# A decoder's opening on eight cores: digit comparisons against a table, counts placed earlier, clears and loads moved to other engines

## The diff under test

VectorE builds a table of the digits 0 to 7 (one memset and three doublings) in the tile of the masks, and the digit comparisons become `tensor_tensor` with it, eight digits at a time; a second copy of the low digits, lowered by 32, is made for the upper half of the 64 values. Four rounds of the counts stand in slot 10, ahead of the turning of x1; the other four stay in slot 13, and the order of the one-hot pieces on VectorE follows. Three of the four clears of query stacks move from GpSimd to ScalarE; the DMA issues of the output bias and of the four gate tensors move from ScalarE to SyncE, behind the key and value weights; the addition of 1 to the gate's exponential moves from VectorE to ScalarE. TensorE gets 12 matmuls with unread results ahead of its first wait and 6 ahead of y.

```diff
--- before.py
+++ after.py
@@ -36,9 +36,11 @@
 CP = T // (2 * HI)
 CR = PAIRS // CP
 
-COUNTS = (range(0, 1), range(1, 4), range(4, CR))
+COUNTS = (range(0, 4), range(4, CR))
 BOTH = 2
 HALF_TILE = PAIRS // 2 // BOTH
+TOGETHER, DIGITS = 8, LO // 2
+OPENING_SPARE = (12, 6)
 GPC = P // (HD * HG)
 STACK = 3 * HD + 2
 EPS = 1e-5
@@ -247,6 +249,7 @@
             hi_i = early_sb("hi_i", [P, PAIRS], I32)
             lo_b = early_sb("lo_b", [P, PAIRS], BF16)
             hi_b = early_sb("hi_b", [P, PAIRS], BF16)
+            up_b = lo_i[:, :].bitcast(BF16)[:, 0:PAIRS]
         q_late = [sb(f"q_stack{n}", [P, HG, T], F32R) for n in range(2, NG)]
         x1 = sb("x1", [P, NT, D])
         x1T = sb("x1T", [P, DC, T])
@@ -263,6 +266,7 @@
                   keep["room"][:, :].bitcast(BF16).rearrange("p (b v q) -> p b v q", b=BOTH, v=LO)]
         cntT = sb("cntT", [P, NT, T], BF16)
         mask = sb("mask", [P, NT, T], BF16)
+        digit_table = mask[:, :, :].rearrange("p t q -> p (t q)").rearrange("p (v q) -> p v q", v=DIGITS)
         mx = sb("mx", [P, NT, NH])
         later = [w[:, 1, :, :].rearrange("p e h -> p (e h)") for w in wqkv]
         room = [x[:, n * T:(n + 1) * T] for x in later for n in range(E_ * 3 * FW // T)]
@@ -352,7 +356,6 @@
         PART_DMAS, MAX_DMAS = 16 * 3, 16 * 2
         stacked = {k: [signal(f"{k}_stacked{g}", PART_DMAS) for g in range(NG)] for k in "qk"}
         k_cleared = sem("k_stacks_cleared")
-        q_cleared = sem("q_stacks_cleared")
         mhi_ready = signal("max_hi_ready", NG)
         mstacked = [signal(f"max_stacked{g}", MAX_DMAS) for g in range(NG)]
         probs_ready = signal("probs_ready", weighed_before(NH * NT))
@@ -375,6 +378,12 @@
         sim_floored = sem("sim_floored")
         sim_root = sem("sim_root")
         gate_exp = sem("gate_exp")
+        bout_in = sem("output_bias_in")
+        gate_opened = sem("gate_opened")
+        q_early_cleared = sem("q_early_stacks_cleared")
+        q_third_cleared = sem("q_third_stack_cleared")
+        q_fourth_cleared = sem("q_fourth_stack_cleared")
+        digits_made = sem("digit_table_made")
         pre_steps = Steps(sem("front_pre_steps"))
         att_steps = Steps(sem("front_att_steps"))
         SLOTS = NG * NT
@@ -414,8 +423,7 @@
                     eng.wait_ge(done.full, done.at(b))
 
         row_loads = [(gamma[:, :], a["L0_attn_gamma"]),
-                     (beta[:, :], a["L0_attn_beta"]),
-                     (out_row[:, :], a["L0_attn_bout"].partition_broadcast(P))]
+                     (beta[:, :], a["L0_attn_beta"])]
         out_loads = [(wcT[:, :], a["L0_attn_WCT"]),
                      (woutT, a["L0_attn_WoutT"].rearrange("(k p) n -> p k n", p=P))]
         kv_loads = [(wdT[:, :, :], a["L0_xattn_W_kv_downT"].rearrange("(k p) n -> p k n", p=P)),
@@ -453,6 +461,9 @@
                 sp.dma_start(ctxT[:, :, :], a["ctxT"].rearrange("(c p) t -> p c t", p=P)).then_inc(ctxT_in, 16)
                 for dst, src in kv_loads:
                     sp.dma_start(dst, src).then_inc(kv_in, 16)
+                sp.dma_start(out_row[:, :], a["L0_attn_bout"].partition_broadcast(P)).then_inc(bout_in, 16)
+                for dst, src in gate_loads:
+                    sp.dma_start(dst, src).then_inc(gates_in, 16)
                 for dst, src in late_loads:
                     sp.dma_start(dst, src).then_inc(late_in, 16)
 
@@ -485,7 +496,8 @@
                 f = plan[(k + "T", c)]
                 sp.wait_ge(f.read, f.at(b))
                 if k == "q":
-                    sp.wait_ge(q_cleared, g + 1)
+                    cleared = (q_early_cleared, q_early_cleared, q_third_cleared, q_fourth_cleared)[g]
+                    sp.wait_ge(cleared, 2 if g < 2 else 1)
                 rows = slice((g % GPC) * HG * HD, (g % GPC + 1) * HG * HD)
                 parts = (hi_part, lo_part, hi_part) if k == "k" else (hi_part, hi_part, lo_part)
                 for j, part in enumerate(parts):
@@ -556,15 +568,10 @@
                             pool.tensor_tensor(x[:, :, :], x[:, :, :],
                                                out_row[:, :].unsqueeze(1).broadcast_to([P, NT, D]), ALU.add)\
                                 .then_inc(xd_ready.sem, 1)
-                            for g in range(2):
-                                pool.memset(q_stacks[g][:, :, :].bitcast(F32), 0.0).then_inc(q_cleared, 1)
-
-                    pool.wait_ge(x1_ready.sem, x1_ready.at(n, 1))
-                    pool.memset(q_stacks[2][:, :, :].bitcast(F32), 0.0).then_inc(q_cleared, 1)
                     pool.wait_ge(hot_ready.sem, hot_ready.at(n, 2))
                     f = plan[("v", DC - 1)]
                     pool.wait_ge(f.read, f.at(n))
-                    pool.memset(q_stacks[3][:, :, :].bitcast(F32), 0.0).then_inc(q_cleared, 1)
+                    pool.memset(q_stacks[3][:, :, :].bitcast(F32), 0.0).then_inc(q_fourth_cleared, 1)
                 yield
 
             def start(n, b):
@@ -601,8 +608,6 @@
                 act.dma_start(d_row[:, :], a["L0_attn_D"].partition_broadcast(P)).then_inc(d_in, 16)
                 for dst, src in row_loads:
                     act.dma_start(dst, src).then_inc(row_in, 16)
-                for dst, src in gate_loads:
-                    act.dma_start(dst, src).then_inc(gates_in, 16)
             act.wait_ge(gate_w_in, 16)
             act.activation(decay[:, :], gate_pack[0:SS, 2 * DC * SS + 1:2 * DC * SS + 2], ACT.Exp).then_inc(w_ready, 1)
             act.mul(neg_bg[:, :], gate_pack[:, 2 * DC * SS:2 * DC * SS + 1], -1.0).then_inc(w_ready, 1)
@@ -637,36 +642,45 @@
                     f = plan["gate"]
                     act.wait_ge(f.full, f.at(n))
                     act.activation(gate_e, f.ap[:, 0:HT], ACT.Exp, bias=neg_bg[:, :], scale=-1.0).then_inc(f.read, 1)
+                    act.wait_ge(f.read, f.at(n))
+                    act.activation(gate_d, gate_e, ACT.Copy, bias=1.0).then_inc(gate_opened, 1)
                     act.wait_ge(wc_in, 16 * len(out_loads))
                     act.wait_ge(row_in, 16 * len(row_loads))
                     for c in range(DC):
                         act.mul(woutT_g[:, c, :], woutT[:, c, :], gamma[:, c:c + 1]).then_inc(w_ready, 1)
-                    act.wait_ge(gates_in, 16 * len(gate_loads))
-                    for k in range(2):
-                        act.activation(gate_sig[k][:, :], gate_sig[k][:, :], ACT.Exp, scale=-1.0).then_inc(gate_exp, 1)
+                    act.wait_ge(consts, CONSTS)
+                    for g in range(2):
+                        clear_stack(g, q_early_cleared)
                 if slot == 7:
                     copy_out(n, "cT", cT[:, :])
                     for c in range(DC):
                         chunk_high(n, c, "k")
                 if slot == 8:
                     features(n, "hnT", ft)
+                    act.wait_ge(gates_in, 16 * len(gate_loads))
+                    for k in range(2):
+                        act.activation(gate_sig[k][:, :], gate_sig[k][:, :], ACT.Exp, scale=-1.0).then_inc(gate_exp, 1)
                 if slot == 10:
                     for c in range(DC):
                         f = plan[("v", c)]
                         act.wait_ge(f.full, f.at(n))
                         act.copy(v1[:, 2 * c:2 * c + 2, :, 0:HD],
                                  f.ap[:, :].rearrange("p (i h d) -> p i h d", i=2, h=NH)).then_inc(f.read, 1)
+                    counted(n, COUNTS[0])
                 if slot == 11:
                     features(n, "x1T", x1T)
-                    counted(n, COUNTS[0])
+                    clear_stack(2, q_third_cleared)
                 if slot == 12:
                     for c in range(DC):
                         chunk_high(n, c, "q")
                 if slot == 13:
-                    for rounds in COUNTS[1:]:
-                        counted(n, rounds)
+                    counted(n, COUNTS[1])
                     make_logs(n)
                 yield
+
+            def clear_stack(g, cleared):
+                act.activation(q_stacks[g][:, :, :].rearrange("p h t -> p (h t)"),
+                               ones_sq[:, 0:1].broadcast_to([P, HG * T]), ACT.Copy, scale=0.0).then_inc(cleared, 1)
 
             def make_logs(n):
                 act.wait_ge(consts, CONSTS)
@@ -765,7 +779,7 @@
 
             def output_row():
                 dve.wait_ge(row_full, 1)
-                dve.wait_ge(row_in, 16 * len(row_loads))
+                dve.wait_ge(bout_in, 16)
                 dve.tensor_tensor(out_row[:, :], banks[0].ap[:, 0:D], out_row[:, :], ALU.add).then_inc(out_row_ready, 1)
 
             def expert_squares():
@@ -828,13 +842,23 @@
 
             def one_hot(half, digits):
                 cols = slice(half * PAIRS // 2, (half + 1) * PAIRS // 2)
-                digit = lo_b[:, cols].rearrange("p (b q) -> p b q", b=BOTH)
-                for v in digits:
```

(74 more changed lines are left out.)

## The program it belongs to

```python
# block 1: a gated state-space layer
gate = sigmoid(x @ Wg + bg); u = gate * (x @ WB)
states = scan(lambda state, u_t: A * state + u_t, u)        # A = exp(A_log)
y = states @ WC.T + D * x
hn = layernorm(y + x) * gamma + beta
x = layernorm(x + hn @ Wout.T + bout)                        # this is x1 in the kernel

# block 2: attention of each query to 64 indexed rows of the context, with repeats
q = (x @ W_q.T).reshape(b, nq, H, HD)
c_sel = (ctx @ W_kv_down.T)[batch, indices]
k, v = split(c_sel @ W_kv_up.T)
attn = softmax(q . k * SCALE over the 64 indices)
x = layernorm(x + (attn . v) @ W_out.T)
# blocks 3 to 6: experts, circuit attention, memory, feed-forward
```

## Where the time went without the edit

| | |
|---|---|
| median of 3 executions | 377.21 us (376.1 to 378.4) |
| profiled execution, its own time | 377.41 us |
| its span, slowest core (core 1) | 375.6 us |
| spans of the eight cores | 368.5 to 375.6 us |
| busy: PE, DVE, ACT, POOL | 309.3, 281.2, 158.4, 89.5 us |
| granted TensorE clock, mean of core 1 | 0.891 |
| first 10 us: PE busy | 0.00 us |
| product of beta and Wout (L1106), start and length | 18.27, 2.05 us, after 3.92 us of waiting for the DMA of Wout |
| output products (L1071, 16 of them), start and length | 33.18, 3.69 us |
| turning of the masks (L1153), start | 68.13 us |
| first score matmul (L1184), start | 69.75 us |

### Profiler output for the unedited kernel

How to read it: one execution, slowest core, us unless ns; L and a number is a source line. 1 busy time by engine, 2 the same in 40 slices (tenths; PEclk the granted TensorE clock), 3 DMA queues, 4 the chain that set the end, 5 groups by cost and what they waited for, 6 DMA issues and landing times. The chain is left out here.

```text
span 375.6 us, 5172 instructions; the slowest of 8 cores (368.5 to 375.6 us)
## 1 busy us (share of the span) xinstructions
PE 309.3 (82%) x1686; PEld 223.8 (60%) x1686; DVE 281.2 (75%) x850; ACT 158.4 (42%) x311; POOL 89.5 (24%) x103
## 2 busy tenths in 40 slices
PE   0488199789999988976999999999996595879982
PEld 0245159435656544444999945899996475735631
DVE  5199974578988874794895668887998887787572
ACT  0203136924755677504132343585755122186400
POOL 8307115270000000013157546210000202160020
PEclk9959757555999999997899999999999875899998
DMA  5714809700040400006034662300000000000000
GB/s 115 216 34 73 95 3 126 156 0 2 2 114 0 115 0 3 2 0 206 20 97 128 158 146 59 112 2 0 3 2 0 0 1 2 0 0 2 0 1 30
DMA packets 24915, 19.01 MB, mean 51 GB/s; under 512 B 6616, under 2 KB 22552, under 8 KB 24888
## 3 DMA queue, kind: packets, MB, share of 16 engines
q1 hardware_dynamic: 23336, 18.25, 21.1%
q10 hardware_dynamic: 1552, 0.42, 0.9%
HBM read 15.13 MB, written 0.26 MB: 41 GB/s over the span
## 5 line engine op out<-in xcount | busy, mean ns | idle before, releaser
L936 DVE CUSTOM_DVE_ANT_0 bank<-bank,mask 128x512 f32<-128x512 f32 x64 | 43.3, 706 | 7.3 <-PE bank L1184 7.0
L1184 PE MATMUL bank<-k_stack,q_stack 128*128 128x512 f32 x64 | 31.6, 540 | 2.2 <-DVE mx L936 2.2
L1203 PE MATMUL bank<-q_stack,k_stack 128*128 128x512 f32 x64 | 26.6, 435 | 1.3 <-ACT e L739 0.9
L959 DVE SCALAR_TENSOR_TENSOR probs<-e,cntT 128x512 f32<-128x512 f32 x30 | 20.3, 686 | 9.0 <-ACT e L739 8.9
L1978 PE MATMUL bank<-wqkv_high,e_nT_high 128*128 128x384 f32 x64 | 22.7, 355 | 0.5 <-DVE e_nT_low L1688 0.5
L1519 POOL TENSOR_TENSOR e_w_low<-room,e_w_high 128x1024 fp32r<-128x1024 f32 x8 | 19.1, 2397 | 16.4 <-ACT e_w_high L1603 16.4
L2394 POOL TENSOR_TENSOR m_rstd<-m_ve,m_neg_half 128x2 f32<-128x2 f32 (+1 forms) x9 | 7.6, 843 | 64.5 <-DVE m_ve L2550 41.9
L739 ACT ACTIVATE e<-bank 128x512 f32<-128x512 f32 x30 | 17.7, 598 | 11.9 <-PE bank L1203 11.7
L734 ACT ACTIVATE probs<-bank 128x512 f32<-128x512 f32 x34 | 20.1, 597 | 5.8 <-PE bank L1203 4.8
L575 POOL TENSOR_TENSOR rstd<-ve,neg_half 128x4 f32<-128x4 f32 x2 | 2.1, 1056 | 85.5 <-DVE ve L807 85.5
L1184 PEld LDWEIGHTS bank<-k_stack,q_stack 128*128 128x128 f32 x64 | 14.3, 232 | 13.4 <-DVE mx L936 10.2
(11 more groups left out here) (397 smaller groups left out, 861.0 us busy)
## 6 DMA issues: line engine op xcount, KB each, us to landing
room<-in_L_ffn_w_dram SPq DMA_DIRECT2D x8, 512.0 KB, 4.4
q_stack<-wqkv_high SPq DMA_DIRECT2D x12, 128.0 KB, 5.4
k_stack<-wqkv_high SPq DMA_DIRECT2D x8, 128.0 KB, 5.7
room<-in_L_ffn_k_proj_dram SPq DMA_DIRECT2D x2, 512.0 KB, 5.1
m_fw_raw<-in_L_ffn_o_proj_dram SPq DMA_DIRECT2D x1, 1024.0 KB, 6.3
m_fw_raw<-in_L_attn_w2T_dram SPq DMA_DIRECT2D x1, 1024.0 KB, 5.4
ft<-in_xT_dram SPq DMA_DIRECT2D x1, 512.0 KB, 9.5
x<-in_x_dram SPq DMA_DIRECT2D x1, 512.0 KB, 11.5
```

Of the source, the lines that this page charges most:

```text
L936: dve.tensor_tensor_reduce(f.ap[:, :], f.ap[:, :], mask[:, i, :], 1.0, TINY, ALU.add, ALU.max, mx[:, i, hd:hd + 1]).then_inc(f.read, 1)
L959: dve.scalar_tensor_tensor(out=probs[:, k % (2 * HG), :], in0=e[:, weighed_before(k) % AHEAD, :], scalar=1.0, in1=cntT[:, t, :], op0=ALU.m ...
L1184: pe.matmul(f.ap[:, :], q_stacks[g][:, hd % HG, i * P:(i + 1) * P], k_stacks[g // 2][:, hd % HG, :], start=True, stop=True).then_inc(f.ful ...
L1203: pe.matmul(f.ap[:, :], k_stacks[g // 2][:, n, t * P:(t + 1) * P], q_stacks[g][:, n, :], start=not logged, stop=True).then_inc(f.full, 1)
```

## Forecast, written ahead of the run

The prediction took the opening as one chain through changing engines, from gate to scores. It summed 1.5 + 3 - 1 + 6.4 = 9.9 us, less 1 us for clears and digits: 368.3 us, range 364.5 to 372.5.

## Measured

The kernel now needs 2.6% less time.

The changed kernel takes 368.54 us, the median of 4 executions (364.91 to 369.46), against 377.8 us for the kernel before (376.1 to 382.12, 4 executions); the ratio is 0.9738, 95% interval 0.9697 to 0.978. The forecast was 368.3 us. In some executions of a kernel the cores of a die run at a lower granted clock and take some per cent longer: the ratios here leave these executions out, the medians of all executions do not, and a run that had too few others has no ratio.

A forecast was written before the change was run, and what follows sets the result against it.

The forecast's parts named there:

- table comparison of 1024 elements: Digit comparisons on VectorE: 0.65 us against 0.88 for eight single ones, assuming twice the f32 sums' rate; seven last 4.5 us.
- slowness of the 40 comparisons: VectorE's comparisons before the change: 0.18 us each beside GpSimd's clears, until 41.07 us; without clears 0.11 each.
- 6.4 us: Time leaving the path behind x1's turning: the single round of counts there and the three behind the queries.
- overhang of about 1 us: Four rounds of counts, 5.78 us, fill TensorE's wait and run about 1 us past x1.
- wait of 7.65 us: TensorE's wait ahead of x1's turning, which four rounds of counts were to fill.
- y was to start 1.5 us earlier: Opening: scan could end about 4 us earlier, but TensorE needs Wout and runs 6 unread matmuls; y from 21.64 us.
- ScalarE's table load at 15.16 us: Start of the opening: the gate waits for ScalarE, which issues DMAs until 15.16 us and only then loads its table.
- 1 us taken off for clears and digits: Deduction from the 9.9 us sum: 1 us for ScalarE's clears and the second half's digits.
- VectorE term: x1 gains 3 us more as table comparisons free VectorE near the output products' end; turning near 42.5 instead of 47.04 us.
- counts term: Four rounds move into TensorE's wait: 6.4 us leave the path, against about 1 us of overhang past x1.

## Review

### Why the prediction came out right, and which of its terms did not

**What made the kernel faster.** The kernel went from 377.8 to 368.5 us (ratio 0.9738, 0.9697 to 0.978). The median core reaches the experts 9.2 us earlier, and 7.6 of these were gained by the start of the attention masks (64.46 to 56.83 us): 1.5 ahead of hn, and 5.9 from hn to the masks (38.68 to 32.78 us). The 5.9 have two causes, which runs separated: VectorE reaches the first output sum earlier, and TensorE does four rounds of the counts in its wait for x1. With the counts alone put back behind x1 the stretch takes 34.90 us, so the rest of the change is worth 3.8 us by itself; with everything but the place of the counts undone it takes 35.23 us, so the place is worth 3.45 us by itself, and that kernel takes 372.7 us beside 377.5 us for the kernel before. The two shares overlap by 1.3 us: whichever comes second adds only 2.1 us (counts) or 2.45 us (VectorE), as both draw on TensorE's wait for x1. On VectorE, from hn to the first output sum the cores take 12.74 us with the digits compared one at a time beside GpSimd's clears, 9.58 us with the same comparisons and no clears beside them, and 8.07 us with the table, with or without clears beside it.

**VectorE, right in mechanism and size.** The prediction said that a table comparison of 1024 elements takes 0.65 us where eight single ones take 0.88, and that the output sums, and x1 with them, would come 3 us earlier in relation to hn. The trace shows 0.62 us, and 11.11 us from hn to the sum before against 8.07 after; x1 kept 2.6 of the 3.0 us (15.73 to 13.10 us from hn). "VectorE: DVE Perf Modes" of the Trainium skill, section "What auto-detection actually checks", has a `tensor_tensor` on 16-bit tensors reaching the mode with two elements a cycle; 1024 elements in 0.62 us, against 512 f32 elements in 0.65 us, agree.

**The clears, right before and idle after.** The prediction laid the slowness of the 40 comparisons (0.18 instead of 0.11 us) to GpSimd's clears. Shown: 56 single comparisons take 8.96 us with the clears beside them and 5.80 us without. It is a halt and not a slower rate: in the kernel before, VectorE finishes no comparison between 33.7 us and the end of the second clear at 37.19 us, and then starts one every 0.10 us. But the table alone cures this: with the clears back on GpSimd the table comparisons keep 0.62 us and the kernel takes 367.56 us (ratio 0.9716, 0.9665 to 0.9768). The two parts of the change remove one cost, and one of them was enough. "SBUF — State Buffer" of the Trainium skill, section "Who interferes with whom", has `tensor_scalar` in its two-port modes fully blocked for the length of a GpSimd instruction that was issued first, and `tensor_tensor` with two inputs in SBUF in contention only with GpSimd's reads; both agree with these numbers, as a clear only writes.

**The counts, the term that was too large.** The prediction let 6.4 us leave the path behind x1's turning, for an overhang of about 1 us: 5.4 us net. On the median core 5.6 us left it (turning to masks 21.5 to 15.9 us) and the overhang is 2.1 us (x1 to its turning 1.43 to 3.51 us): 3.5 us net. The overhang of 1 us is what the wait of 7.65 us leaves when x1 comes 3 us earlier and the counts take 5.78 us. The counts took 6.2 to 6.3 us. And where the output products ran into a stretch at 1.2 GHz (5.1 to 5.4 us on four cores, 3.7 before), they took room from the wait: with the counts put back behind x1 it was 3.3 to 3.6 us on such cores and 5.0 on the others. (The 7.65 us themselves are core 1's; on three of the eight cores before, the wait was 5.2 to 5.5 us.) So the overhang was 2.5 to 2.6 us on the four cores with slow output products and 1.0 to 1.7 us on the four others. Of the 6.4 us, 5.6 left: the three rounds behind the queries gave 4.3 us, and the single round of 1.75 us ahead of them only 1.3, since it had covered the copy of x1T, for which TensorE now waits 0.72 us.

**The gate, the loads and the unread matmuls.** y was to start 1.5 us earlier; by the median it is 0.7 us, and hn is 1.5 us earlier. The moved DMA issues give this: hn starts at 23.5 to 24.9 us in the five kernels that issue them from SyncE, one of them without the unread matmuls, and at 25.5 to 26.4 us in the three that issue them from ScalarE (the kernel before, the changed one with the issues back, and the one with all but the counts' place undone). The row that the forecast went by, ScalarE's table load at 15.16 us, is that of the slowest core; over the eight cores this load starts between 8.58 and 15.16 us, median 10.7. With the five DMA issues back on ScalarE the load moves from 2.7 to 11.9 us and hn by 1.0 us, but by the median the masks start at the same time (56.84 against 56.83 us). Without the 18 unread matmuls y's products take 3.75 instead of 1.99 us, and the masks again start at the same time over all cores (56.78 us), while the output products stay at 3.7 us on every core. For the typical core, neither part alone buys anything at the masks that these runs can show. What the moved issues do change is the latest core. With the issues on ScalarE the latest of the eight scans starts at 20.36, 18.78 and 19.90 us, with them on SyncE at 16.2 to 16.6 us. A core that was late there stayed late: these three start their masks 4.3, 3.2 and 2.8 us behind the median, where the latest core of the other five kernels is 1.0 to 2.6 us behind. How much of the kernel's time this gives is not shown, as other delays decide the slowest core too.

**Why the total fits all the same.** The opening was forecast at 8.9 us, after 1 us taken off for clears and digits that then cost nothing to speak of, and gained 7.6. The rest came where nothing was forecast: 0.4 us up to the last copy of the attention, and 1.2 us at the border to the experts. There five unread matmuls take 1.24 us instead of 2.29 on core 0, at 2.4 GHz instead of 1.2, and six of eight cores take 10.9 instead of 12.4 us. In the two kernels with the first counts behind x1's turning none of 16 cores takes 10.9 us; in the six kernels with them ahead 30 of 48 do, between three and eight of the eight. So in these traces the gain comes only with the counts ahead, and not on every core: with the clears back on GpSimd only three cores had it, and that kernel was no slower (367.56 us). By what chain the clock's level goes with a change some 100 us ahead of it is open. And the slowest core ends 4.5 us behind the median before and 4.8 us after, for different reasons: before, a late scan; after, a stretch at a granted clock of 0.69 in the experts. Over the four executions after, that distance lay between 1.2 and 5.1 us, and nothing in the forecast fixed it. So the hit within 0.3 us is a VectorE term that was right, a counts term too large by 1.9 us, a gain behind the masks that was not seen, and luck in how these and the slowest core's delay add up.

### What to carry to other kernels

Price each part of a change on the profile that the other parts leave: a wait of 7.65 us offers only what remains once its cause is shortened (3.3 to 5.0 us here), and two cures of one contention are worth one. On several cores read a stretch that waits for DMAs on all of them, as the slowest core's rows carry its own bad luck (a table load at 15.16 us where the median was 10.7). Products made quicker by a higher clock early on are a gain only if the slower level does not fall on the next ones: here 1.8 us saved on y's products stood beside 1.5 to 1.7 us lost on the output products of half the cores.

### What the runs showed of the hardware that was not expected

- The granted clock of the profile read 1.00 in the stretch from 14 to 21 us on a core without unread matmuls, while y's eight products took 3.75 us; with 18 unread matmuls ahead they took 1.99 us on the same core, also at 1.00. Without them that core's trace has no record of the clock before 25.5 us. Where there is no record yet, the durations tell TensorE's rate and the column does not. "TensorE: Matmul & The Clock Gate" of the Trainium skill, Part 1, has the slow state as the default that activity releases; the durations agree with it.
- A `tensor_scalar` on bf16 met by GpSimd's clear of another tile was held until the clears ended (three comparisons lasted 3.4 to 3.5 us each, the median one 0.18), while a `tensor_tensor` on bf16 beside the same clears kept 0.62 us.
- ScalarE fills a 128x2048 tile with zeros, by a copy with scale 0, about as fast as GpSimd's memset: 3.70 us for two on ScalarE, 3.55 us for two on GpSimd.
- Issuing the output bias and four loads of 4 to 8 KB from ScalarE in the opening took 5.8 us on one core and 12.4 us on another of the same execution, 0.6 to 3.9 us for a single issue.
- The place of 64 small matmuls at 34 us went with the level at which TensorE's clock stood at the border near 158 us. With them behind the turning of x1 the five matmuls there took 2.1 to 2.3 us on 16 of 16 cores. With them ahead they took 1.24 us, at 2.4 GHz, on 30 of 48 cores of six kernels: on six of eight in the changed kernel and with the DMA issues back, on eight without the unread matmuls, on three with single comparisons and with the clears back, and on four with all of these undone.
